# V of two head pairs in one projection, from rounded high and low parts

## The diff under test

V of two units (a group) is projected together: their two weight tiles of 128 columns are loaded side by side (`wvg`), rounded to a high part by ScalarE, and the rest is taken by GpSimd. A product is then three passes over 256 columns, with the keys' high and low parts, which are there already for K. Each unit does three of the six key tiles: the odd unit ahead of a group does its first three, and the even unit that begins the group its last three. The two buffers of V hold groups in place of units. V of units 0 and 1 is still projected in float32, both in unit 0. The last unit has no projection of V any more. ScalarE's loops over the units are unrolled.

```diff
-    V = [sb(f"V{u}", [P, KT, P]) for u in range(2)]
+    V = [sb(f"V{g}", [P, 2, KT, P]) for g in range(2)]
...
+    def value_part(u):
+
+        return ((u + 1) // 2, 0) if u % 2 else (u // 2, VT)
...
+        def values_low(i):
+
+            pool.wait_ge(wv_high, i)
+            nc.gpsimd.tensor_tensor(wv_lo[:, :, :], wvg[:, :, :], wv_hi[:, :, :].bitcast(F32), ALU.subtract)\
+                .then_inc(wv_low, 1)
...
+            weights_low(2 * i + 2)
+            values_low(i + 1)
+            sums(2 * i, 0, split=False)
             sums(2 * i + 1, 1)
...
+        def v_part(u):
+
+            g, t0 = value_part(u)
+            act.wait_ge(v_done, u + 2)
+            nc.scalar.activation(V[g % 2][:, :, t0:t0 + VT, :].rearrange("p a k n -> p k a n"),
+                                 psS[1][:, 0:KT * P].rearrange("p (k a n) -> p k a n", k=VT, a=2), ACT.Copy).then_inc(v_out, 1)
+
+        def values_high(i):
+
+            act.wait_ge(ld_vg, 16 * i)
+            nc.scalar.activation(wv_hi[:, :, :], wvg[:, :, :], ACT.Copy).then_inc(wv_high, 1)
...
             k_high(u + 1, other)
-            v_copy(u, par)
+            if u == 0:
+                v_copy(0)
+                v_copy(1)
+            else:
+                v_part(u)
             q_high(u + 1, other)
             rows(u)
             if split:
                 weights_high(u + 2)
+            if u % 2 == 0 and u // 2 + 1 < GROUPS_V:
+                values_high(u // 2 + 1)
...
+        def project_v(u, tiles):
+            if tiles[0] == 0:
+
+                pe.wait_ge(ld_v, 16 * (u + 1))
+                if u == 1:
+
+                    pe.wait_ge(v_out, 1)
+            for t in tiles:
+                last = nc.tensor.matmul(psS[1][:, P * t:P * t + P], kvT[:, 0, KEY_AT[t]:KEY_AT[t] + P], wv[:, :],
+                                        start=True, stop=True)
+            if tiles[-1] == KT - 1:
+                last.then_inc(v_done, 1)
+
+        def project_v_part(u):
+            g, t0 = value_part(u)
+            b = g // (GROUPS_V // B)
+
+            pe.wait_ge(wv_low, g)
+            for t in range(VT):
+                at = KEY_AT[t0 + t]
+                dst = psS[1][:, 2 * P * t:2 * P * t + 2 * P]
+                hi, lo = [w[:, :, :].rearrange("p a n -> p (a n)") for w in (wv_hi, wv_lo)]
+                nc.tensor.matmul(dst, kv_hi[:, b, at:at + P], hi, start=True, stop=False)
+                nc.tensor.matmul(dst, kv_hi[:, b, at:at + P], lo, start=False, stop=False)
+                last = nc.tensor.matmul(dst, kv_lo[:, b, at:at + P], hi, start=False, stop=True)
             last.then_inc(v_done, 1)
...
             pe.wait_ge(exp_done, u * STU)
-            project_v(u, vb)
+            project_v_part(u)
...
         max_scores(0, 0, 0)
         max_scores(0, 0, 1)
-        project_v(0, 0)
+        project_v(0, range(KT))
         next_max(0, 0, (2, 3))
...
         project_k(0)
-        next_max(0, 0, range(4, 2 * QT))
+        next_max(0, 0, (4, 5))
+        project_v(1, range(VT))
+        next_max(0, 0, (6,))
+        project_v(1, range(VT, KT))
+        next_max(0, 0, (7,))
```

In the last unit the wait for the exponentials of the unit before moves from the projection to the second score tile:

```diff
-            pe.wait_ge(exp_done, u * STU)
-            project_v(u, 1)
             max_rows(u)
...
-            pe.wait_ge(v_out, u + 1)
+            pe.wait_ge(exp_done, u * STU)
             score_tile(u, par, 1)
```

More of the change, by code:

```diff
@@ L43 @@
 LAST_SUMS = 4
+GROUPS_V = UNITS // 2
+VT = KT // 2
 COMB_AT = 10
@@ L77, in build @@
     wv = sb("wv", [P, P])
+    wvg = sb("wvg", [P, 2, P])
+    wv_hi = sb("wv_hi", [P, 2, P], F32R)
+    wv_lo = sb("wv_lo", [P, 2, P], F32R)
     wq_hi = sb("wq_hi", [P, 2, P], F32R)
@@ L148, in build @@
     bias_ready, con_normed = sem("bias_ready"), sem("con_normed")
+    ld_vg, wv_high, wv_low = (sem(n) for n in ("ld_vg", "wv_high", "wv_low"))
     kv_high, kv_low, wq_high, wq_low = (sem(n) for n in ("kv_high", "kv_low", "wq_high", "wq_low"))
@@ L260, in load_v, with load_vg @@
             sp.dma_start(wv[:, :], wqkv[u % PAIRS][:, 2, :]).then_inc(ld_v, 16)
+        def load_vg(i):
+            if i > 1:
+                sp.wait_ge(wv_low, i - 1)
+            a = 2 * i % PAIRS
+            sp.dma_start(wvg[:, :, :], wqkv[a:a + 2, :, 2, :].rearrange("a p n -> p a n")).then_inc(ld_vg, 16)
         def load_wo(u):
@@ L267, in _ @@
         load_qk(1)
+        load_vg(1)
         for u in range(UNITS):
@@ L270, in _ @@
                 load_qk(u + 2)
-            if u + 1 < UNITS:
-                load_v(u + 1)
+            if u == 0:
+                load_v(1)
+            if u % 2 == 0 and u // 2 + 2 < GROUPS_V:
+                load_vg(u // 2 + 2)
             if u >= 2:
@@ L365, in _ @@
         latents_normed(1)
-        sums(0, 0)
+        weights_low(2)
+        values_low(1)
+        sums(0, 0, split=False)
         expert_weights_low(0, w1s)
@@ L371, in _ @@
         with pool.Fori(1, PAIRS - 1) as i:
-            sums(2 * i, 0)
+            weights_low(2 * i + 2)
+            values_low(i + 1)
+            sums(2 * i, 0, split=False)
             sums(2 * i + 1, 1)
@@ L408, in k_high, with v_copy @@
             nc.scalar.activation(KH[nb][:, :].rearrange("p (a n) -> p a n", a=2), key_halves, ACT.Copy).then_inc(k_hi, 1)
-        def v_copy(u, par):
+        def v_copy(u):
             act.wait_ge(v_done, u + 1)
-            nc.scalar.activation(V[par][:, :, :].rearrange("p k n -> p (k n)"), psS[1][:, 0:KT * P], ACT.Copy).then_inc(v_out, 1)
+            nc.scalar.activation(V[0][:, u, :, :].rearrange("p k n -> p (k n)"), psS[1][:, 0:KT * P], ACT.Copy).then_inc(v_out, 1)
+        def v_part(u):
[6 more added lines that the diff above has]
+            nc.scalar.activation(wv_hi[:, :, :], wvg[:, :, :], ACT.Copy).then_inc(wv_high, 1)
         def exp_tile(u, par, b, n):
@@ L486, in _ @@
         inputs_high(1)
-        with act.Fori(1, PAIRS // 2) as i:
+        for i in range(1, PAIRS // 2):
             unit(2 * i, 0, 0)
             unit(2 * i + 1, 1, 0)
-        with act.Fori(PAIRS // 2, PAIRS - 1) as i:
+        for i in range(PAIRS // 2, PAIRS - 1):
             unit(2 * i, 0, 1)
@@ L493, in _ @@
         unit(UNITS - 2, 0, 1, split=False)
-        v_copy(UNITS - 1, 1)
         rows(UNITS - 1)
@@ L988, in weigh_values @@
                     cols = slice(DH * h, DH * h + DH)
-                    last = nc.tensor.matmul(value_bank(u)[cols, :], V[par][:, j, cols], PR[par][:, j, h, :], start=j == 0,
+                    last = nc.tensor.matmul(value_bank(u)[cols, :], V[u // 2 % 2][:, u % 2, j, cols], PR[par][:, j, h, :], start=j == 0,
                                             stop=j == KT - 1)
@@ L1061, in score_tiles @@
             score_tile(u, par, 0)
-            pe.wait_ge(v_out, u + 1)
+            pe.wait_ge(v_out, u + 2)
             score_tile(u, par, 1)
```

## What the kernel has to compute

```python
x = _layernorm(features, gm, bm)              # the context
lat = _layernorm(latents, gl, bl)             # the normalised tokens
q = lat @ Wq                                  # 16 heads of 64
kv_input = jnp.concatenate([x, lat], axis=1)  # 154 + 512 keys
k = kv_input @ Wk
v = kv_input @ Wv
sim = einsum('bhqd,bhfd->bhqf', q * SCALE, k)
sim = sim - max(sim)
alphas = softmax(sim)
out = einsum('bhqf,bhfd->bhqd', alphas, v)
return out.reshape(b, q_len, INNER) @ Wo
```

## Where the time went without the edit

| what | value |
|---|---|
| time, median of 3 runs | 372.02 us (371.96 to 373.08) |
| time of the profiled execution | 371.98 us |
| its span | 370.2 us |
| busy: TensorE (PE) | 347.7 us, 94% |
| busy: VectorE (DVE) | 257.5 us, 70% |
| busy: GpSimd (POOL) | 214.0 us, 58% |
| busy: ScalarE (ACT) | 177.5 us, 48% |
| share of PE in the chain that ended last | 85% |
| granted TensorE clock, all 40 slices of the span | 9 (90% or more) |

### One profiled run, no edit

How to read it: one execution, slowest core, us unless ns; L and a number is a source line. 1 busy time by engine, 2 the same in 40 slices (tenths; PEclk the granted TensorE clock), 3 DMA queues, 4 the chain that set the end, 5 groups by cost and what they waited for, 6 DMA issues and landing times.

```text
span 370.2 us, 5741 instructions
## 1 busy us (share of the span) xinstructions
PE 347.7 (94%) x2105; PEld 210.6 (57%) x2105; DVE 257.5 (70%) x440; ACT 177.5 (48%) x224; POOL 214.0 (58%) x126
## 2 busy tenths in 40 slices
PE   0679999999999999999999999999999999989996
PEld 0257474747474747474747474747474645456562
DVE  5897885848484848484848484848484856478664
ACT  2158472727272727272727272727272566138230
POOL 3356979876767667676767575858584842500000
PEclk9999999999999999999999999999999999999999
DMA  6610000000000000100000000000000000420062
GB/s 142 211 35 16 7 16 14 18 28 2 28 2 28 2 28 2 28 2 28 2 28 2 28 3 28 4 26 7 9 7 9 7 2 9 160 70 2 4 196 90
DMA packets 13696, 12.32 MB, mean 33 GB/s; under 512 B 2260, under 2 KB 10952, under 8 KB 13672
## 3 DMA queue, kind: packets, MB, share of 16 engines
q1 hardware_dynamic: 13384, 11.92, 10.6%
q10 hardware_dynamic: 288, 0.07, 0.1%
HBM read 11.39 MB, written 0.59 MB: 32 GB/s over the span
## 4 chain that ended last, share of the span: by engine, by line
PE 85%; DVE 6%; ACT 6%; issue 1%; DMA 1%; POOL 1%; DVEq 0%
PE psS L979 22%; PE psX L989 21%; PE psX L953 6%; PE psS L946 5%; ACT PR L419 5%; PE psX L999 4%; PE psX L1018 4%; PE psS L923 3%; PE psX L910 2%; PE psS L928 2%; PE psX L912 2%; PE psX L911 2%; PE psX L967 2%; PE psS L989 1%; PE psS L930 1%; PE psS L929 1%
## 5 line engine op out<-in xcount | busy, mean ns | idle before, releaser
L353 POOL TENSOR_TENSOR SUM<-SUM,PR 128x1024 f32<-128x1024 f32 x62 | 147.2, 2374 | 5.8
L649 DVE TENSOR_REDUCE nm<-psX 128x2 f32<-128x672 f32 x128 | 104.6, 853 | 15.7 <-PE psX L953 14.5
L348 POOL TENSOR_TENSOR SUM<-PR 128x1024 f32<-128x1024 f32 x16 | 38.4, 2397 | 83.4 <-ACT PR L419 71.2
L989 PE MATMUL psX<-PR,V 128*64 128x512 f32 x360 | 83.2, 596 | 0.0
L419 ACT ACTIVATE PR<-psS,kbias 128x1024 f32<-128x1024 f32 x32 | 34.0, 1113 | 93.0 <-PE psS L979 92.9
L419 ACT ACTIVATE PR<-psS 128x1024 f32<-128x1024 f32 x64 | 65.5, 1027 | 12.5 <-PE psS L979 11.5
L629 DVE STREAM_TRANSPOSE dturn<-psX 128x512 f32<-128x512 f32 x15 | 10.8, 717 | 62.7 <-PE psX L999 62.7
L989 PEld LDWEIGHTS psX<-PR,V 128*64 128x64 f32 x360 | 24.6, 137 | 45.2 <-issue 45.2
L953 PE MATMUL psX<-KH,QH 64*128 64x336 f32 x256 | 40.9, 354 | 2.6 <-DVE nm L649 1.1
L979 PE MATMUL psS<-QH,KH 64*128 64x512 f32 x192 | 40.2, 414 | 2.2 <-ACT PR L419 0.2
L953 PEld LDWEIGHTS psX<-KH,QH 64*128 64x128 f32 x256 | 24.0, 184 | 27.0 <-issue 13.2
(11 more groups left out here) (183 smaller groups left out, 481.3 us busy)
## 6 DMA issues: line engine op xcount, KB each, us to landing
PR<-comb_rows SPq DMA_DIRECT2D x32, 128.0 KB, 3.0
wqk<-in_wqkv SPq DMA_DIRECT2D x16, 128.0 KB, 2.1
wv<-in_wqkv SPq DMA_DIRECT2D x16, 64.0 KB, 1.7
wop<-in_wo SPq DMA_DIRECT2D x16, 64.0 KB, 1.8
w1s<-in_w SPq DMA_DIRECT2D x1, 544.0 KB, 6.1
w3s<-in_w SPq DMA_DIRECT2D x1, 544.0 KB, 7.8
x_tok<-in_xt SPq DMA_DIRECT2D x2, 256.0 KB, 3.5
acc<-in_xT SPq DMA_DIRECT2D x1, 512.0 KB, 8.4
```

The lines of the kernel that those rows point to most:

```text
L348: nc.gpsimd.tensor_tensor(s[:, :, :], pr[:, 0], pr[:, 1], ALU.add).then_inc(sum_step if tiles > 2 else sum_done, 1)
L353: nc.gpsimd.tensor_tensor(s[:, :, :], s[:, :, :], pr[:, t], ALU.add)\
L649: nc.vector.tensor_reduce(nm2[:, n // 2, n % 2, :], psX[n % 2][:, :].rearrange("p (h n) -> p h n", h=2)[:, :, 0:HALF], AX.X, ALU.max, nega ...
L989: last = nc.tensor.matmul(value_bank(u)[cols, :], V[par][:, j, cols], PR[par][:, j, h, :], start=j == 0, stop=j == KT - 1)
```

## On the chip

Faster: a run takes 0.51% less time than it did.

The changed kernel takes 371.03 us (median of 11 runs, 369.59 to 371.50), the kernel before in the same session 373.08 us (371.71 to 373.35). The ratio is 0.9949, with a 95% interval of 0.9932 to 0.9965: about 1.9 us faster (the medians differ by 2.05). The times of each kernel fall into two groups; both medians lie in the later group, and both profiled executions in the earlier one. The profiled execution of the changed kernel took 369.91 us.

What follows compares the result with a forecast made beforehand. The prediction took TensorE to bound the repeated units, with VectorE's join limiting how much saving is kept. It summed 372.0 - 3.4 - 0.1 + 0.9 to about 369.6 us, range 367.8 to 371.3 us, chance of faster 0.84.

Steps and rivals of the forecast that it cites:

- a product of 256 columns: V projection of a unit: 0.115 to 0.12 us per product if weight loads stay hidden, nine about 1.06 us, against 1.34.
- The forecast of 3.4 us for 13 units: Units 2 to 14: 0.26 us less in each from the shorter V projection, 3.4 us in all.
- The rival: V projection: weight loads don't hide, 0.155 us a product, nine cost 1.40 us, kernel ends at 373.7; chance of slower 0.05.
- VectorE's join of the row maxima caps the saving: Ahead of the turn of row maxima: the 1.80 us join sets how much of about 0.28 us a unit is kept.
- The room: Ahead of the turn: TensorE can come 0.29 us earlier before it runs into the join; the saving just fits.
- unit 1 gains little: Unit 1: little of the saving was counted there, against 0.26 us in units 2 to 14.
- the last unit about 0.1 us: Last unit: loses its whole projection, but its join ends when that has nearly ended; 0.1 us less.
- the start pays: Unit 0: two half projections of about 0.7 us ahead of the last two score products delay VectorE's maxima, about 0.9 us.
- the roundings of the V weights fall into idle time: Every second unit: ScalarE's and GpSimd's roundings of the new weights fall into their idle time; no time was counted.

## Review

### Why the prediction was right, and where its sizes were off

The main cause of the outcome: the projection of V lies on the path of each unit, and in its new form it takes TensorE 1.06 us in place of 1.34. Units 1 to 14, from the turn of the row maxima in the one to the turn in the other, take 234.52 us in place of 237.96, which is 3.44 us. The start of the kernel takes 1.39 us of that back, since V of unit 1 is now projected there between score products that VectorE waits for. With the projections put back to float32 and all else of the change kept, the same stretch takes 238.04 us and the kernel is 0.33% slower than before it was changed (interval 0.10% to 0.55%), so nothing else of the change gains.

The kernel took 371.03 us, inside the forecast range of 367.8 to 371.3 us but near its upper end. The kernel before had 372.02 us when the forecast was made and 373.08 us beside the result, so the difference says more than the time: about 2 us (1.9 by the ratio, 2.05 by the medians), where 2.4 were forecast. The terms of the forecast, 3.4 and 0.1 us less and 0.9 us more, add up to 369.4 and not to the 369.6 us that it gives, a slip that by luck brought it nearer.

- That a product of 256 columns takes 0.115 to 0.12 us, and the nine about 1.06 us, was right: the chain has 0.12 us each and 1.06 us in all. The forecast of 3.4 us for 13 units met 3.44 us. The rival, with weight loads that don't hide and 0.155 us for a product, did not come about.
- That VectorE's join of the row maxima caps the saving was right as a mechanism, and its size was wrong. The room was put at 0.29 us a unit, with the saving just fitting in. With only one of the three passes kept, which spares TensorE 0.72 us more, a unit still became 0.18 us shorter, and only then did the turn wait for the join; so the room was 0.26 and 0.18, about 0.44 us. The step that was wrong: the turn's first weight load, which began at 167.27, was taken as held by the join, which ended at 167.06. It waited for the output projection ahead of it, in the kernel before:

```profile
166.84 1.02 PE L1018 MATMUL psX<-on,wop 128*128 128x512 f32 x2
```

The second of these two records begins at 167.27 in the trace, and the load with it. Where the join is the last to end, the load begins 0.06 us after it (184.72 and 184.78, with one pass). From 167.06, 0.06 us and 0.14 us for the load lead to 167.26, 0.44 us ahead of the turn at 167.70.

- Why the join, an operation on 8 values a partition, takes 1.8 us was not said in the prediction, and the runs show it: at the start, with no addition running, it takes 0.17 us, and in units 1 to 15 it ends 0.03 to 0.04 us after an addition of GpSimd, before the change, after it, and in every run that keeps the additions whole. With the additions halved (about 1.3 us in place of 2.4), the kernel with one pass fell from 368.05 to 358.51 us, and its units 1 to 14 from 232.06 to 224.85 us. The Trainium skill, "SBUF — State Buffer", section "SBUF: two separate sides", says that VectorE and GpSimd lock a pair of ports for a whole instruction, and that a VectorE operation with two SBUF inputs blocks against a GpSimd operation that reads SBUF; by that rule the join should wait for the end of an addition, and the trace agrees (184.97 and 185.00 in the changed kernel). Why only 0.03 us of the join, and not its 0.17 us, are left behind the addition is not explained.
- That unit 1 gains little and the last unit about 0.1 us was right: 0.03 and 0.08 us. The last unit lost its whole projection, and TensorE now idles 1.14 us ahead of the turn, until the join ends; what it no longer does there is spent waiting.
- That the start pays was right, and the term was too small: 0.9 us, where the trace has 1.39. V of unit 1 is projected there in two halves, each ahead of one of the last score products of unit 0. A half was sized at 0.7 us, and from its start to that of the score product behind it took 0.83 and 0.87 us: six records of 0.11 us, and 0.16 to 0.20 us more, which the unbroken run of twelve pays once (1.53 us from its start to that of the product behind it, at 0.11 us a record). VectorE's last maximum ended at 27.85 in place of 26.46. With the two halves left out the first turn went back from 28.46 to 27.07 us and the kernel to 0.9922 of the time before (0.9949 with them); of the 1.39 us, 1.26 us are still there at the turn of unit 14.
- That the roundings of the V weights fall into idle time was right: with them in place and the projection in float32, the units lasted as long as before the change (238.04 and 237.96 us).

The terms add up to 2.6 us, and the profiled executions have 2.0 us; half a microsecond of the difference is the start's.

### What to carry to other kernels

When a matrix product is already on the path, count its TensorE time by the number of records and columns in the chain, and look next to what the following instruction waits for: a saving is kept only until another engine ends last, and a weight load that starts late may be waiting for the matmul ahead of it and not for its own operand, which hides how much room is left. Work that is moved into a gap at the start has to fit into the gap with its own wait: here it waited for a copy that ended after the gap did. A small VectorE operation with two SBUF operands that always ends with a GpSimd instruction is probably held by it, which shorter GpSimd instructions will show. Where such an operation has become the last to end, they can be worth more than less work for TensorE: here two passes less gave 1.9 us, and halved additions 9.5 us on top (both leave out a part of the result). Halved additions with all three passes, where TensorE is the later one, were not run.

### What the runs showed of the hardware that was not expected

The start of the kernel varies between executions of the same code. Up to the first turn the changed kernel has the same code as with its projections put back to float32, with one pass of three, and with one pass and halved additions; the first turn of the row maxima came at 28.46, 28.09, 29.46 and 28.13 us. The float32 projection of V of unit 0 shows the difference. In the timeline of the changed kernel and of the run with one pass it is

```profile
19.18 1.60 PE L999 MATMUL psS<-wv,kvT 128*128 128x128 f32 x12
```

```profile
19.47 2.76 PE L999 MATMUL psS<-wv,kvT 128*128 128x128 f32 x12
```

In the first its records follow each other at 0.112 us, in the second at 0.213 us, 1.9 times as long. The windows of the run with one pass over the projection (busy times of the engines, then the granted clock) read a clock of 1.00, the upper of the two levels of 2.4 and 1.2 GHz:

```profile
19.47:22.10 2.63, 2.63 (x14) 2.57 (x12) 1.54 (x3) 2.09 (x4) 2.63 (x3) 1.00 0.12 35
```

But that 1.00 is not measured. The clock records of this trace begin only at 21.93 us, with the upper level, and the view counts the time ahead of them as full; the page of the kernel before, with full clock in all 40 slices, has the same gap up to 17.88 us. In the four executions of the same start the records begin at 17.59, 17.05, 21.93 and 17.04 us, listed as the turns above: where the clock rose later, the turn came later. TensorE had worked on the first K until about 17.7 us in the late execution, idled 0.91 us from there, and was in the score products and this projection, at the slow spacing, when the clock rose. Why it came 4.3 us later than in the changed kernel is not shown. The Trainium skill, "TensorE: Matmul & The Clock Gate", Part 1, says that a kernel's first matmuls run at the lower level, for a time that varies from run to run; the traces agree, by the spacing of 0.213 us ahead of the rise and by its place.

The times of both kernels lie in two groups 1.3 to 1.4 us apart (371.7 to 372.0 and 373.1 to 373.4 us before; 369.6 to 369.9 and 370.8 to 371.5 us after). A late rise could explain the later group: the one profiled execution that has it took 368.55 us, beside 367.10, 367.56 and 369.23 us for the same kernel. Only single executions were profiled, so it isn't shown.
